# Projections of a graph attention layer as plain fp32 products instead of three-term split products

### What does this kernel compute?

```python
nx = layernorm(x, ln1_g, ln1_b)
q = (nx @ Wq + bq).reshape(B, S, HEADS, HEAD_DIM)      # k and v alike
scores = einsum('bqhd,bkhd->bhqk', q, k) / sqrt(HEAD_DIM)
scores = where(adj_mask[:, None, :, :], scores, -1e9)
out = einsum('bhqk,bkhd->bqhd', softmax(scores), v).reshape(B, S, H)
x = x + out @ Wo + bo
nx = layernorm(x, ln2_g, ln2_b)
return x + gelu(nx @ W1 + b1, approximate=False) @ W2 + b2
```

### Which lines change?

Keys, queries, values and the output projection are computed as plain fp32 products of the raw weights and the unsplit activations; the halves of these operands and the instructions that make them are gone. The MLP products stay split. Thirteen dummy (warm-up) products stand where sixteen stood. The adjacency of the first pair is loaded on its own, ahead of the second pair of graphs. The first pair's queries leave PSUM on VectorE instead of ScalarE, and so do the copies of the first MLP sums (`up_out`). The transposed heads and the second normalised operand are double-buffered, `pre` has one buffer of its own for the second pair. The orders on all engines are written anew.

```diff
-    WARM = (10, 3, 1, 2)
+    WARM = (10, 1, 2)
...
+            sp.dma_start(adj_u8[:, 0:2, :], adj[:, 0:2, :]).then_inc(adj0_in, 16)
             load_pair(1)
             load_wide(qkv_raw[:, V, :, :], wv, qkv_in[V])
-            sp.dma_start(adj_u8[:, :, :], adj).then_inc(adj_in, 16)
+            sp.dma_start(adj_u8[:, 2:G, :], adj[:, 2:G, :]).then_inc(adj_in, 16)
...
-            def heads_hi(g):
+            def heads_out(g):
                 act.wait_ge(pv_mm, g + 1)
-                if g > 0:
-                    act.wait_ge(wo_mm, g)
-                nc.scalar.activation(oT_hi[:, :, :], o_ps, ACT.Copy).then_inc(o_hi_done, 1)
+                if g > 1:
+                    act.wait_ge(wo_mm, g - 1)
+                nc.scalar.activation(oT[:, g % 2, :, :], o_ps, ACT.Copy).then_inc(o_out, 1)
...
+            def up_out(i, c):
+                dve.wait_ge(up_mm, FT // 2 * i + c + 1)
+                dve.wait_ge(mlp_lo_done, CHUNKS)
+                nc.vector.tensor_copy(pre[i][:, 2 * c:2 * c + 2, :], halves_of(UP_BANKS[i][c])).then_inc(pre_done, 1)
...
-            def project_upper(n, dst, i, m):
-                pe.wait_ge(w_lo[n], KT)
+            def project(n, i, m):
+                pe.wait_ge(qkv_in[n], 16)
                 for k in range(KT):
-                    pe.wait_ge(hi_done[k], i + 1)
-                    for w in (wqkv_hi, wqkv_lo):
-                        nc.tensor.matmul(dst, w[:, n, k, m * P:(m + 1) * P], nt_hi[:, i % 2, k, :],
-                                         start=(k == 0 and w is wqkv_hi), stop=False)
-
-            def project_lower(n, dst, i, m):
-                for k in range(KT):
-                    pe.wait_ge(lo_done, KT * i + k + 1)
-                    mm = nc.tensor.matmul(dst, wqkv_hi[:, n, k, m * P:(m + 1) * P], nt_lo[:, i % 2, k, :],
-                                          start=False, stop=(k == KT - 1))
+                    pe.wait_ge(nt_done[k], i + 1)
+                    mm = nc.tensor.matmul((k_ps if n == K else q_ps)(i, m), qkv_raw[:, n, k, m * P:(m + 1) * P],
+                                          nt_sb[:, i % 2, k, :], start=(k == 0), stop=(k == KT - 1))
                 mm.then_inc(k_mm if n == K else q_mm, 1)
...
             def out_projection(g):
-                pe.wait_ge(wo_lo_done, 1)
-                pe.wait_ge(o_lo_done, g + 1)
-                split_product(wo_ps, lambda k: oT_hi[:, k, :], lambda k: oT_lo[:, k, :],
-                              lambda k: wo_hi[:, k, :], lambda k: wo_lo[:, k, :], range(KT)).then_inc(wo_mm, 1)
+                pe.wait_ge(wo_in, 16)
+                pe.wait_ge(o_out, g + 1)
+                for k in range(KT):
+                    mm = nc.tensor.matmul(wo_ps, oT[:, g % 2, k, :], wo_sb[:, k, :], start=(k == 0), stop=(k == KT - 1))
+                mm.then_inc(wo_mm, 1)
...
             weights_transposed(0, 0)
+            values(1, 0)
+            values(1, 1)
+            scores(2)
             weights_transposed(0, 1)
-            values(1)
-            scores(2)
+            keys(2)
             weighted_values(0)
-            keys(2)
```

More of the change, by code:

```diff
@@ L63, in build_gnn_layer @@
         w2_hi, w2_lo = (w[:, 1, :].rearrange("p (f c) -> p f c", f=FT) for w in (mlp_hi, mlp_lo))
-        pre = mlp_raw[:, :, :].rearrange("p i (f t) -> p i f t", f=FT)
+        pre = [mlp_raw[:, 0, :].rearrange("p (f t) -> p f t", f=FT), sb("pre1", [P, FT, T2])]
         cols = sb("cols", [P, 6 * KT + FT])
@@ L83, in build_gnn_layer @@
         nx = sb("nx", [P, 2, 2, H])
-        nt_sb = sb("nt_sb", [P, KT, T2])
-        nt_hi = sb("nt_hi", [P, 2, KT, T2], F32R)
-        nt_lo = sb("nt_lo", [P, 2, KT, T2], F32R)
+        nt_sb = sb("nt_sb", [P, 2, KT, T2])
         q_sb = sb("q_sb", [P, PAIRS, KT, T2])
@@ L97, in build_gnn_layer @@
         pT = sb("pT", [P, 2, HEADS, S])
-        oT_hi = sb("oT_hi", [P, KT, S], F32R)
-        oT_lo = sb("oT_lo", [P, KT, S], F32R)
+        oT = sb("oT", [P, 2, KT, S])
         stats2 = sb("stats2", [P, G, 6])
@@ L106, in build_gnn_layer @@
         n2_sb = sb("n2_sb", [P, KT, T2])
-        n2_hi = sb("n2_hi", [P, PAIRS, KT, T2], F32R)
-        n2_lo = sb("n2_lo", [P, PAIRS, KT, T2], F32R)
+        n2_hi = sb("n2_hi", [P, 2, KT, T2], F32R)
+        n2_lo = sb("n2_lo", [P, 2, KT, T2], F32R)
         h_sb = sb("h_sb", [P, 2, T2])
@@ L166, in build_gnn_layer @@
         x0_half_in = sem("x0_half_in")
+        adj0_in = sem("adj0_in")
         adj_in = sem("adj_in")
@@ L191, in build_gnn_layer @@
         nt_done = [sem(f"nt{k}_done") for k in range(KT)]
-        hi_done = [sem(f"hi{k}_done") for k in range(KT)]
-        lo_done = sem("lo_done")
         k_mm = sem("k_mm")
@@ L208, in build_gnn_layer @@
         pv_mm = sem("pv_mm")
[L209 to L212, removed]
+        o_out = sem("o_out")
         wo_mm = sem("wo_mm")
@@ L344, in _ @@
             inv_std(0)
-            pool.wait_ge(nx_done, 2)
-            weights_lo(Q)
             inv_std(1)
             masks(0)
-            weights_lo(V)
-            inv_std(2)
-            lower_half(1)
             masks(1)
             masks(2)
-            masks(3)
+            inv_std(2)
+            add_out_bias(0)
             normalise(0, 0)
             normalise(0, 1)
+            add_out_bias(1)
             mlp_lower(0)
             inv_std(3)
-            lower_half(2)
-            add_out_bias(0)
             normalise(1, 0)
@@ L363, in _ @@
             normalise(2, 0)
-            add_out_bias(1)
+            mlp_lower(1)
+            mlp_lower(2)
             normalise(2, 1)
-            mlp_lower(1)
             normalise(3, 0)
-            lower_half(3)
             normalise(3, 1)
+            masks(3)
+            add_out_bias(2)
+            inv_std2(0)
             normalise(4, 0)
-            inv_std2(0)
-            add_out_bias(2)
             normalise(4, 1)
             normalise(5, 0)
-            mlp_lower(2)
+            add_mlp_bias(0)
             mlp_lower(3)
@@ L378, in _ @@
             inv_std2(1)
-            mlp_lower(4)
             normalise(6, 0)
             normalise(6, 1)
+            add_mlp_bias(1)
+            add_out_bias(3)
+            normalise(7, 0)
+            normalise(7, 1)
+            mlp_lower(4)
             mlp_lower(5)
             mlp_lower(6)
+            inv_std2(2)
             mlp_lower(7)
[L385 to L390, removed]
             inv_std2(3)
@@ L409, in transposed_out @@
                 act.wait_ge(t_mm, KT * (i + 1))
-                act.wait_ge(lo_done, KT * i)
+                if i > 1:
+                    act.wait_ge(v_mm, 2 * i - 2)
                 for k in range(KT):
-                    nc.scalar.activation(nt_sb[:, k, :], t_ps(i, k), ACT.Identity,
+                    nc.scalar.activation(nt_sb[:, i % 2, k, :], t_ps(i, k), ACT.Identity,
                                          scale=ln_cols[:, 0, k:k + 1], bias=ln_cols[:, 1, k:k + 1])\
@@ L418, in first_transposed_out @@
                 act.wait_ge(t_mm, 1)
[L419 to L423, removed]
+                nc.scalar.activation(nt_sb[:, 0, 0, :], t_ps(0, 0), ACT.Identity,
+                                     scale=ln_cols[:, 0, 0:1], bias=ln_cols[:, 1, 0:1]).then_inc(nt_done[0], 1)
             def keys_out(i, ks=range(KT)):
@@ L429, in keys_out, with queries_out @@
                                          bias=bias_cols[:, K, k:k + 1]).then_inc(k_out, 1)
-            def queries_out(i, ks=range(KT)):
-                for k in ks:
-                    act.wait_ge(q_mm, KT * i + (k + 1 if i == 0 else KT))
+            def queries_out(i):
+                act.wait_ge(q_mm, KT * (i + 1))
+                for k in range(KT):
                     nc.scalar.activation(q_sb[:, i, k, :], q_ps(i, k), ACT.Identity,
@@ L468, in n2_out @@
                         .then_inc(n2_done, 1)
[L470 to L474, removed]
             def gelu(i, f):
@@ L479, in gelu @@
                     act.wait_ge(pre_done, FT // 2 * i + f // 2 + 1)
-                    sums_of = pre[:, i, f, :]
+                    sums_of = pre[i][:, f, :]
                 else:
@@ L503, in _ @@
             keys_out(1)
-            out_weights_hi()
+            exps(1, 0, 5)
             queries_out(1)
@@ L507, in _ @@
             transposed_out(2)
[L508 to L511, removed]
+            exps(1, 5, 8)
+            exps(2, 0, 5)
+            heads_out(0)
+            exps(2, 5, 8)
             weights_out(1)
@@ L515, in _ @@
             queries_out(2)
-            exps(3, 1, 4)
+            exps(3, 1, 8)
+            heads_out(1)
             weights_out(2)
-            heads_hi(1)
-            exps(3, 4, 6)
             transposed_out(3)
-            exps(3, 6, 8)
-            exps(4, 0, 4)
+            exps(4, 0, 6)
             weights_out(3)
-            exps(4, 4, 5)
-            heads_hi(2)
-            exps(4, 5, 7)
+            heads_out(2)
+            exps(4, 6, 7)
             keys_out(3)
@@ L530, in _ @@
             queries_out(3)
```

(286 more changed lines are left out.)

44 lines of the change are left out of this document (1 added, 43 removed).

### What does the profiler show before the change?

How to read it: one execution, slowest core, us unless ns; L and a number is a source line. 1 busy time by engine, 2 the same in 40 slices (tenths; PEclk the granted TensorE clock), 3 DMA queues, 4 the chain that set the end, 5 groups by cost and what they waited for, 6 DMA issues and landing times.

```text
span 109.4 us, 2874 instructions; the slowest of 8 cores (107.6 to 109.4 us)
## 1 busy us (share of the span) xinstructions
PE 100.0 (91%) x960; PEld 92.8 (85%) x960; DVE 72.4 (66%) x297; ACT 80.2 (73%) x256; POOL 51.4 (47%) x56
## 2 busy tenths in 40 slices
PE   4996998979969999999699999999999999999990
PEld 4994886778958979788598898889999999999990
DVE  0469378899885999798981865449833776162711
ACT  3316649899988999989697998559629999395400
POOL 2104558689796597797557286910740000000000
PEclk9999999999999999999999999999999999999999
DMA  3997998810000000000000000000000200002302
GB/s 79 236 214 108 252 285 261 274 34 0 0 6 0 0 0 12 0 0 6 0 3 0 6 0 0 0 0 9 0 0 0 84 18 0 0 0 96 102 0 96
DMA packets 5342, 5.96 MB, mean 54 GB/s; under 512 B 464, under 2 KB 5072, under 8 KB 5328
## 3 DMA queue, kind: packets, MB, share of 16 engines
q1 hardware_dynamic: 4912, 5.39, 18.4%
q10 hardware_dynamic: 416, 0.39, 1.2%
HBM read 4.73 MB, written 1.05 MB: 53 GB/s over the span
## 4 chain that ended last, share of the span: by engine, by line
PE 62%; DVE 10%; DMA 9%; ACT 5%; issue 5%; POOL 3%; SPq 3%; DVEq 0%
PE bank L1059 21%; PE bank L1078 21%; DMA xs<-in_x 9%; PE bank L998 4%; PE bank L893 3%; PE bank L984 3%; DVE pw L655 3%; PE bank L921 3%; ACT pw L441 3%; PE bank L1011 2%; PE bank L927 2%; DVE pT L669 1%; PE bank L1031 1%; POOL nt_lo L295 1%; DVE stats L700 1%
## 5 line engine op out<-in xcount | busy, mean ns | idle before, releaser
L441 ACT ACTIVATE pw<-pw,min_z 128x128 f32<-128x128 f32 x64 | 24.9, 399 | 2.9 <-DVE min_z L655 2.9
L734 DVE TENSOR_TENSOR h_lo<-h_sb,h_hi 128x256 fp32r<-128x256 f32 x32 | 14.2, 456 | 10.7 <-ACT h_sb L490 10.7
L311 POOL TENSOR_TENSOR pw<-pw,rinv 128x512 f32<-128x512 f32 x16 | 17.0, 1073 | 5.9 <-DVE rinv L663 5.9
L1059 PE MATMUL bank<-n_hi,mlp_hi 128*128 128x256 f32 x64 | 18.4, 288 | 1.0 <-POOL mlp_lo L325 0.9
L1078 PE MATMUL bank<-mlp_hi,h_hi 128*128 128x256 f32 x64 | 18.2, 284 | 0.1
L1059 PE MATMUL bank<-n_lo,mlp_hi 128*128 128x256 f32 x64 | 18.0, 281 | 0.0
L1059 PE MATMUL bank<-n_hi,mlp_lo 128*128 128x256 f32 x64 | 18.0, 281 | 0.0
L1078 PE MATMUL bank<-mlp_hi,h_lo 128*128 128x256 f32 x64 | 17.9, 280 | 0.0
L1078 PE MATMUL bank<-mlp_lo,h_hi 128*128 128x256 f32 x64 | 17.9, 279 | 0.0
L655 DVE CUSTOM_DVE_ANT_0 pw<-bank,mask_add 128x128 f32<-128x128 f32 x64 | 14.3, 281 | 2.6 <-PE bank L984 2.6
L1059 PEld LDWEIGHTS bank<-n_hi,mlp_hi 128*128 128x128 f32 x64 | 12.1, 189 | 1.6 <-POOL mlp_lo L325 1.1
(11 more groups left out here) (83 smaller groups left out, 244.1 us busy)
## 6 DMA issues: line engine op xcount, KB each, us to landing
mlp_raw<-in_w SPq DMA_DIRECT2D x2, 1024.0 KB, 12.8
xs<-in_x SPq DMA_DIRECT2D x3, 256.0 KB, 10.3
out<-xs SPq DMA_DIRECT2D x3, 256.0 KB, 2.2
qkv_raw<-in_wk ACTq DMA_DIRECT2D x1, 256.0 KB, 3.5
qkv_raw<-in_wq SPq DMA_DIRECT2D x1, 256.0 KB, 6.3
qkv_raw<-in_wv SPq DMA_DIRECT2D x1, 256.0 KB, 7.0
wo_sb<-in_wo SPq DMA_DIRECT2D x1, 256.0 KB, 10.9
out<-xs SPq DMA_DIRECT2D x2, 128.0 KB, 1.7
```

Of the source, the lines that this page charges most:

```text
L311: nc.gpsimd.tensor_tensor(pw[:, u, hs, :], pw[:, u, hs, :], rinv[:, u, hs].unsqueeze(2).to_broadcast([P, HPT, S]), ALU.mult).then_inc(p_do ...
L441: nc.scalar.activation(pw[:, u, h, :], pw[:, u, h, :], ACT.Exp, bias=min_z[:, u, h:h + 1], scale=-1.0, accum_out=sums[:, u, h:h + 1]).then ...
L734: nc.vector.tensor_tensor(h_lo[:, n % HB, :], h_sb[:, n % 2, :], h_hi[:, n % HB, :].bitcast(FP32), ALU.subtract).then_inc(h_lo_done, 1)
L1059: mm = nc.tensor.matmul(up_ps(i, f), a[:, k, outs], b[:, i, k, :], start=(n == 0), stop=(n == len(terms) - 1))
```

### How fast was the old version?

| | us |
|---|---|
| median of 3 runs | 111.63 (111.59 to 113.9) |
| the profiled execution | 111.17 |
| its span on the slowest core | 109.4 |
| PE busy | 100.0 (91%) |
| PEld busy | 92.8 (85%) |
| ACT busy | 80.2 (73%) |
| DVE busy | 72.4 (66%) |
| POOL busy | 51.4 (47%) |

### Faster or slower?

Slower: a run takes 10.6% more time than it did.

The changed kernel took 123.38 us (122.75 to 123.86) beside 111.78 us before: ratio 1.106, 95% interval 1.100 to 1.112. It is slower by 11.6 us.

What follows compares the result with a forecast made beforehand. TensorE bounds from 53.11 us; before, the chain changes hands among four engines. 8.4 + 41.4 + 3 = 52.8 us to the first MLP product, 0.3 us earlier, 0.5 us given back behind; predicted 111.2 us, range 108.8 to 113.8.

Steps and rivals of the forecast that it cites:

- The cost of a plain product: Keys, queries, values, output projection: a group of two plain products takes 0.88 us, 0.17 us more than the split one.
- The front with fewer waits: Before the first MLP product: TensorE idle time falls from about 8.3 to about 3 us; that product starts 0.3 us earlier.
- 0.5 us given back behind: Behind the first MLP product's start: three plain groups, each 0.17 us longer, cost 0.5 us.
- the 5.5 us that the forecast added to TensorE's work: 32 plain groups at 0.17 us more each: 5 us ahead of the first MLP product, 0.5 us behind it.
- the end of the 0.89 us wait ahead of the first queries: Start of the kernel: the change takes away this TensorE hole of 0.89 us, part of the idle time expected to shrink.
- The forecast's slow branch: Front: exponentials, maxima and normalisations still pace it, idle falls only 2 us, ending at 115.1 us; slower by over 2%: 0.16.

### Why was the prediction wrong?

**Main cause.** In the kernel before, TensorE waited 0.89 us ahead of the first queries. The change took this wait away and let TensorE run the first keys and queries in one piece, from 8.24 to 11.9 us, and in 17 of 20 core pairs the granted clock fell behind that piece, at 12 to 13 us in the trace, from 1.00 to 0.81 of 2.4 GHz, where it stayed to the end. A core that fell took 121.0 us where one of the same execution that did not took 106.7 us. The changed kernel with nothing but a wait of 1.17 us put in behind the first product group of the first keys (TensorE waits there for a small subtraction on GpSimd) took 110.13 us instead of 123.38 us, with the clock at 0.996 or more on all cores; and the old orders with plain products went from 114.66 us, clock held, to 128.44 us, clock fallen, when the two waits in their start (1.3 and 0.4 us) were taken away. So this one missing wait accounts for 13 us, more than the whole loss of 11.6 us. It sets how likely the fall is, and is not all there is to it: the cores that kept the clock had run the same piece, and the kernel before lost the clock too, in 1 of 60 pairs.

**The cost of a plain product: right.** The prediction put a group of two plain products over 256 columns at 0.88 us against 0.705 us for the group of six fp32r products that it replaces. At full clock it measured 0.865 us.

**The front with fewer waits: right in kind.** It expected TensorE's idle time ahead of the first MLP product to shrink from 8.3 to about 3 us and that product to start at 52.8 us, 44.4 us behind the first product. On core 5 of the changed kernel, at full clock, it started at 50.33 us, 42.9 us behind the first product at 7.43 us, and TensorE was busy for 42.5 us of these: hardly any idle time was left. Counted in the same way, by busy time, the core of before was idle for 4.8 us of this stretch and not for 8.3 us, and TensorE's work grew by 2.7 us and not by 5. The core of before that the forecast was reckoned from took 44.7 us for this stretch, but six of its eight cores about 43.4 us, so part of the gain is against a slow core. With the wait put back, and so the clock, the kernel is 1.9% faster than before (0.981, 0.973 to 0.989), a little better than the 111.2 us forecast. That figure does not follow from the forecast's own terms: 0.3 us gained ahead of the MLP and 0.5 us given back behind make 111.6 - 0.3 + 0.5 = 111.8 us, and no step accounts for the other 0.6 us.

**The extra work alone.** With plain products and nothing else changed the old kernel took 114.66 us, 2.7 us more than before: about half of the 5.5 us that the forecast added to TensorE's work. That the new orders with the splitting gone made up for the rest follows from the 110.13 us with the wait put back; the two were not taken apart.

**The step that failed.** Every term of the sum was taken at a clock of 1.00, because the profile of before shows 1.00 over nearly the whole span. The forecast booked the end of the 0.89 us wait ahead of the first queries as a gain; that the level of the clock might hang on it was in none of its branches. In its place the clock fell to 0.81 from 12 to 13 us on, and that cost 13 us. The forecast's slow branch, 115.1 us by waits that stay, has the wrong mechanism too: the waits did go.

**What it is not.** It is not plain fp32 as such: the same plain products, in the old orders with their waits, held the clock on all cores (0 of 16 pairs fell). Plain fp32 is not needed either: four fp32r products in place of each plain one, in the new orders, still lost the clock in 6 of 24 core pairs, against 17 of 20 with plain ones. It is not the dense rest of the program: in every trace the cores that still had 1.00 at 14 us kept it, through 53 us of MLP products almost without a gap. It is not an unbroken run as such: behind the wait of 1.17 us TensorE worked from 10.04 to 24.14 us without a gap, and the clock held. And it is not the number of dummy products: with thirteen of them, as with sixteen, plain products held the clock with waits between the first products and lost it without.

**What a page says.** The Trainium skill, page "TensorE: Matmul & The Clock Gate", section "Seeing it yourself", describes a peak-current limiter that takes a whole die to 13/16 of the clock, 1.95 GHz, and holds it while the load lasts. The level of 0.81 and its lasting to the end agree with the trace. That a whole die falls does not: cores 6 and 7 ran at 0.832 while cores 4 and 5 of their die ran at 1.000. Nor does its advice to budget 1.95 GHz for dense products on all cores: the kernel before ran its MLP stage on all eight cores at 1.00.

**What stays open.** That it is this limiter was not shown; no record names the cause of a fall. Why some pairs keep the clock behind the same piece is not known. Which length or place of the wait suffices was not tried, and whether it helps by the wait itself, by the subtraction that times it or because all that follows comes later was not taken apart. The share of pairs that fall was compared across two chips: with plain products in the old orders the clock held on one and, without the waits, fell on the other; on each of the two the kernel with waits held (16 of 16 pairs) and the one without did not (6 of 24 and 13 of 16 fell). No trace shows the execution in which the kernel before lost a pair.

### What carries over to other kernels?

Before you add up terms, check that the clock they were measured at will survive the change: closing a wait in the first dense burst on all cores can cost far more than the wait. After a change, look first at the granted clock of each core; where some cores fell and others did not, the two groups are a comparison of clock alone within one execution. If the clock falls behind a burst, a wait of about a microsecond inside it is a cheap trial: here 1.17 us of waiting was worth 13 us.

### What was unexpected of the hardware?

- The granted clock fell to 0.81 within one microsecond, at 12 to just past 13 us, and did not come back to 1.00 in the 100 us and more that followed, even where TensorE had already begun to wait: in the old orders without waits between the first products, core 7 was busy for 0.46 us of the microsecond in which it fell and for 0.30 us of the next. Two of the cores there went on to 0.50 for some 3 us and returned to 0.81.
- It falls by pairs of neighbouring cores: 17 of 20 pairs in the changed kernel, 13 of 16 in the old orders without waits, 0 of 16 in either kernel with waits and plain products, 1 of 60 in the kernel before, and one more in part (0.957).
- A plain fp32 product over 256 columns took 1.73 / 4 = 0.43 us, 3.7 times the 1.41 / 12 = 0.118 us of an fp32r product. The Trainium skill, page "FP8 and Floating Point Precision", section "TensorE Precision Notes", gives four passes for true fp32, which the trace nearly bears out.
